# Top-k attention: thresholds and masks of one pair of heads applied inside the counting of the next

### Which function is being tuned?

```python
q = _l2norm(q)
k = _l2norm(k)
attn = jnp.einsum('bhnd,bhmd->bhnm', q, k) * scale
...
k_num = max(int(N * K_RATIO), 1)      # N = 1024, K_RATIO = 0.5
_, idx = jax.lax.top_k(attn, k_num)
...
attn = jnp.where(mask.reshape(attn.shape), attn, jnp.float32(-1000000000.0))
attn = jax.nn.softmax(attn, axis=-1)
out = jnp.einsum('bhnm,bhmd->bhnd', attn, v)
```

### What was edited?

- The masks are no longer made on `SROW` and turned over. Once a pair's thresholds are known, DVE splits each into two fp16 numbers, PE turns them into rows (16 small matmuls), and ACT copies these into two spare rows of the query operand; the key operand holds ones there. PE then computes the scores again with keys on partitions, already less the threshold (`rows_by_key`). ACT takes the exponential out of PSUM into one of four buffers `P2`, DVE multiplies it by "score >= 0" (`cut_off`), and PE multiplies with the values, four matmuls of 32 columns side by side. The transposes, the copies behind them and the barriers within a pair are gone.
- That work of pair r is done inside the counting rounds of pair r+1: three tiles in each of six rounds (one in the last). From the second round on, where there is such work, DVE counts 6 tiles and ACT 10. The last pair's 16 tiles follow alone.
- After the six rounds ACT counts once, at the middle between the 4th and the 5th largest score below the point; the threshold is the sum of two neighbours of the 8 (twice their middle). The last count at `MID` and the count at the threshold are gone. A row now has to end within 3.1 of the aim (7 possible counts; 8 before), and its half count has to be whole, or the bisection runs.
- The next pair's operands are split by head (`split_heads`) between the sum of bad rows and the reading of the flag.
- The softmax sums are one column of the value operand rather than a second block of 32, and are spread over partitions by four matmuls with a new constant `zsel` ahead of the reciprocals. Operand buffers `QS2` and `KS2` are doubled; 8 of an image's 26 stage barriers are gone.

```diff
+        P2 = [area(108 + 4 * i, 4) for i in range(4)]
...
-        BY_DVE = 7
-        AIM = 4.5
-        BY_ACT = 16 - BY_DVE
-        ACT_PASSES = (EVALS - 1) * BY_ACT + 16 + 16
+        AIM = 4.0
+        NEAREST = 3.1
+
+        def by_dve(r, e):
+            return 6 if r >= 1 and e >= 1 else 7
+
+        ACT_PASSES = [sum(16 - by_dve(r, e) for e in range(EVALS - 1)) + 16 for r in range(4)]
+        DVE_PASSES = [sum(by_dve(r, e) for e in range(EVALS - 1)) for r in range(4)]
+        FOURS = (0, 4, 8, 12, 14, 16)
+        EXPS = [range(3 * e, min(3 * e + 3, 16)) for e in range(6)]
+        MARGIN = 2.0 ** -22
...
-                            for j in range(8):
-                                last = nc.tensor.transpose(PS[:, 2 * (t % 2) + j // 4, (j % 4) * BLK:(j % 4 + 1) * BLK],
-                                                           SROW[:, t, j * BLK:(j + 1) * BLK], k("ident"))
+
+                def rows_by_key(r):
+                    for d in range(18):
+                        if d < 16:
+                            i, j = d // 8, d % 8
+                            if d == 0:
+                                pe.wait_ge(cut_placed, b * 4 + (r + 1))
+                                if r < 3:
+                                    pe.wait_ge(t2_free_act, b * (8 * 4) + (8 * r + 16))
+                                    pe.wait_ge(t2_free_dve, b * (8 * 4) + (8 * r + 16))
+                            if d >= 3:
+                                pe.wait_ge(p2_made, b * 64 + (16 * r + d - 2))
+                            for m in range(2):
+                                last = mm(PS[:, 2 + 2 * (d % 3) + m, :], KS2[r % 2][i][0:98, j * BLK:(j + 1) * BLK],
+                                          QS2[r % 2][i][0:98, chunk(m)], start=True, stop=True)
                             last.then_inc(x2_made, 1)
-                        if t >= 1:
-                            u = t - 1
-                            i, r = u // 8, u % 8
-                            pe.wait_ge(x2_free_act, b * (16 * 4) + (16 * pr + u + 1))
-                            pe.wait_ge(x2_free_dve, b * (16 * 4) + (16 * pr + u + 1))
-                            for j in range(8):
-                                last = mm(PS[0:64, 4 + 2 * i + r // 4, (r % 4) * BLK:(r % 4 + 1) * BLK],
-                                          VT2[:, j, 2 * pr + i, :], PT2[:, u % 2, j * BLK:(j + 1) * BLK],
-                                          start=(j == 0), stop=(j == 7))
+                        if d % 2 == 1 and d >= 3:
+                            i, j = (d - 2) // 8, (d - 2) % 8
+                            pe.wait_ge(p2_made, b * 64 + (16 * r + d - 1))
+                            for n in range(2):
+                                for m in range(2):
+                                    at = 64 * n + 32 * m
+                                    last = mm(PS[at:at + 32, i, :], VT2[:, j - 1 + n, 2 * r + i, :],
+                                              P2[(d - 3 + n) % 4][:, chunk(m)], start=(j == 1), stop=(j == 7))
                             last.then_inc(pv2_done, 1)
+
+                select(0)
+                for r in range(5):
+                    if r < 4:
+                        rows_by_query(r)
+                    if r >= 1:
+                        rows_by_key(r - 1)
+                    if r < 3:
+                        select(r + 1)
+                    if r < 4:
+                        if r == 3:
+                            pe.wait_ge(p2_made, b * 64 + 48)
+                        pe.wait_ge(bad_summed, b * 4 + (r + 1))
+                        mm(PS[0:1, 3, 0:1], BADSUM, k("mean")[:, 0:1], start=True, stop=True).then_inc(bad_total, 1)
+                        if r >= 1:
+                            pe.wait_ge(o2_taken, b * 4 + r)
+                        pe.wait_ge(cut_split, b * 4 + (r + 1))
+                        for t in range(16):
+                            last = mm(PS[96:98, t // 4, (t % 4) * BLK:(t % 4 + 1) * BLK], CUT[:, t, :], k("ident"),
+                                      start=True, stop=True)
+                        last.then_inc(cut_rows, 1)
...
+                for j in range(4):
+                    mm(PS[:, j, :], k("zsel"), O2[:, j // 2, chunk(j % 2)], start=True, stop=True).then_inc(z2_spread, 1)
...
-                            go(E2[:, t % 2, :], SROW[:, t, :], ACT.Exp).then_inc(e2_ready, 1)
...
-                            go(PT2[:, u % 2, 0:CH], PS[:, 2 * (u % 2), :], ACT.Copy).then_inc(x2_free_act, 1)
...
+                for r in range(5):
+                    if r < 4:
+                        for t in range(0, 16, 2):
+                            act.wait_ge(t2_made, b * (16 * 4) + (16 * r + t + 1))
+                            go(SROW[:, t, :].rearrange("p (m n) -> p m n", m=2), PS[:, 4:6, :], ACT.Copy,
+                               scale=float(D2) ** -0.5, accum_out=CNT[:, t:t + 1]).then_inc(t2_free_act, 1)
+                    for e in range(EVALS - 1):
+                        if r < 4:
+                            act.wait_ge(mid_ready, b * (4 * EVALS) + (EVALS * r + e + 1))
+                            for t in range(by_dve(r, e), 16):
+                                signs(t, MID, -1.0)
+                        if r >= 1:
+                            for d in EXPS[e]:
+                                act.wait_ge(x2_made, b * 64 + (16 * (r - 1) + d + 1))
+                                if d >= 4:
+                                    act.wait_ge(pv2_done, b * 32 + (8 * (r - 1) + (d - 4) // 2 + 1))
+                                go(P2[d % 4].rearrange("p (m n) -> p m n", m=2), PS[:, 2 + 2 * (d % 3):4 + 2 * (d % 3), :],
+                                   ACT.Exp, scale=float(D2) ** -0.5).then_inc(e2_made, 1)
+                    if r >= 1:
+                        take_rows(r - 1)
+                    if r < 4:
+                        for g in range(len(FOURS) - 1):
+                            act.wait_ge(four_ready, b * 20 + (5 * r + g + 1))
+                            for t in range(FOURS[g], FOURS[g + 1]):
+                                signs(t, FOUR, -2.0)
+                        if r < 3:
+                            split_heads(r + 1)
+                        act.wait_ge(cut_rows, b * 4 + (r + 1))
+                        act.sem_inc(wait_passed, 1)
+                        for i in range(2):
+                            last = go(QS2[r % 2][i][96:98, :].rearrange("p (m n) -> p m n", m=2), PS[96:98, 2 * i:2 * i + 2, :],
+                                      ACT.Copy)
+                        last.then_inc(cut_placed, 1)
...
+                def cut_off(r, tiles):
+                    for d in tiles:
+                        dve.wait_ge(e2_made, b * 64 + (16 * r + d + 1))
+                        e = P2[d % 4].rearrange("p (m n) -> p m n", m=2)
+                        v.scalar_tensor_tensor(e, PS[:, 2 + 2 * (d % 3):4 + 2 * (d % 3), :], 0.0, e,
+                                               ALU.is_ge, ALU.mult).then_inc(p2_made, 1)
...
+                def count(r, e):
+
+                    n = by_dve(r, e)
+                    for t in range(n):
+                        dve.wait_ge(dve_counted, b * sum(DVE_PASSES) + (counts[0] + 1))
+                        v.tensor_scalar(JUNK[counts[0] % 2], SROW[:, t, :], MID[:, t:t + 1], None, ALU.is_ge, ALU.add,
+                                        accum_out=CNT[:, t:t + 1]).then_inc(dve_counted, 1)
+                        counts[0] += 1
+                    if r >= 1 and e >= 1:
+                        cut_off(r - 1, EXPS[e - 1])
+                    dve.wait_ge(dve_counted, b * sum(DVE_PASSES) + (counts[0] + 2))
...
+                def largest_below(r):
+                    g = 1
+                    for n in range(17):
+                        if n < 16:
+                            if n >= 3:
+                                dve.wait_ge(best_made, b * 64 + (16 * r + n - 2))
+                            v.scalar_tensor_tensor(MK[n % 3], SROW[:, n, :], MID[:, n:n + 1], SROW[:, n, :],
                                                    ALU.is_ge, ALU.subtract, reverse1=True).then_inc(masked, 1)
-                        if t >= 1:
-                            dve.wait_ge(masked, b * 64 + (16 * pr + t))
+                        if n == 0:
+                            continue
+                        t = n - 1
+                        dve.wait_ge(masked, b * 64 + (16 * r + t + 1))
+                        dve.sem_inc(wait_passed, 1)
+                        v.max(BEST[:, t, :], MK[t % 3]).then_inc(best_made, 1)
+                        if t + 1 == FOURS[g]:
+                            a, g = FOURS[g - 1], g + 1
+                            dve.wait_ge(best_made, b * 64 + (16 * r + t + 1))
                             dve.sem_inc(wait_passed, 1)
-                            v.max(BEST[:, t - 1, :], MK[(t - 1) % 2]).then_inc(best_made, 1)
-                        if t == 8:
-
```

(161 more changed lines are left out.)

184 lines of the change are left out of this document (87 added, 97 removed).

### What does the profiler show before the change?

One profiled execution on the slowest core, in us unless ns is written; L12 is line 12 of the kernel. 1 busy time (PEld: TensorE's weight loads), 2 busy tenths in 40 slices (PEclk: granted clock), 3 DMA queues, 4 the chain that ended last, 5 costly groups with the idle time before them and its releaser, 6 DMA issues.

```text
span 11703.6 us, 151199 instructions
## 1 busy us (share of the span) xinstructions
PE 8326.0 (71%) x39528; PEld 3039.3 (26%) x39528; DVE 7408.8 (63%) x12675; ACT 5440.6 (46%) x7132; POOL 3380.1 (29%) x1519
## 2 busy tenths in 40 slices
PE   9889984236988998424698899842369889984236
PEld 3222222133322222213332222221333222222133
DVE  5367756774537775677453777567745377757774
ACT  2335545762233554576223455457622345545762
POOL 4635440000463544000046354400004635440000
PEclk8989996567898999666789899965678889996667
DMA  0000000000000000000000000000000000000000
GB/s 21 11 12 1 1 1 0 0 1 0 15 11 12 1 1 1 0 0 1 0 15 12 11 1 1 1 1 0 1 3 12 13 10 1 1 1 1 0 1 8
DMA packets 20500, 54.21 MB, mean 5 GB/s; under 512 B 6304, under 2 KB 6304, under 8 KB 18592
## 3 DMA queue, kind: packets, MB, share of 16 engines
q1 hardware_dynamic: 10656, 33.14, 0.9%
q10 hardware_dynamic: 9216, 12.60, 0.5%
HBM read 12.16 MB, written 8.39 MB: 2 GB/s over the span
## 4 chain that ended last, share of the span: by engine, by line
PE 61%; DVE 14%; issue 13%; ACT 5%; POOL 3%; DVEq 2%; ACTq 2%; DMA 1%; POOLq 0%; SPq 0%; PEldq 0%
PE PS L322 17%; PE PS L343 9%; PE PS L351 6%; DVE SM L1027 5%; PE PS L592 4%; ACT ARENA L856 3%; PE PS L307 3%; PE PS L583 2%; POOL ARENA L967 2%; PE PS L308 2%; DVE ARENA L1289 2%; PE PS L314 1%; PE PS L315 1%; PE PS L403 1%; PE PS L690 1%
## 5 line engine op out<-in xcount | busy, mean ns | idle before, releaser
L1027 DVE TENSOR_REDUCE SM<-PS 128x1 f32<-128x512 f32 x5120 | 3397.8, 688 | 1564.6 <-PE PS L343 955.5
L715 ACT ACTIVATE ARENA<-PS 128x1024 f32<-128x1024 f32 x2560 | 2615.3, 1023 | 3242.6 <-PE PS L351 1946.1
L991 POOL TENSOR_TENSOR ARENA<-ARENA 128x1024 f32<-128x1024 f32 x896 | 2112.7, 2358 | 2379.1 <-ACT ARENA L715 1837.1
L343 PE MATMUL PS<-ARENA 96*128 96x512 f16 x4096 | 1607.7, 404 | 325.5 <-DVE SM L1027 250.1
L322 PE MATMUL PS<-ARENA 128*32 128x512 f32 (+1 forms) x10240 | 1662.4, 615 | 68.2 <-ACT ARENA L715 61.1
L573 PE MATMUL PS<-K,SM 128*1 128x1 f32 x32 | 3.0, 164 | 2011.2 <-DVE SM L1318 2011.2
L967 POOL TENSOR_TENSOR ARENA<-ARENA 128x1024 f32<-128x1024 f32 x480 | 1128.1, 2350 | 1044.4 <-ACT ARENA L715 1020.7
L1001 POOL COPY ARENA<-X 128x512 f32<-128x512 f32 x32 | 19.4, 613 | 4399.7 <-DVEq L269 4266.7
L351 PE MATMUL PS<-ARENA 98*128 (+1 forms) x4096 | 1242.8, 386 | 7.6 <-DVE ARENA L1042 3.5
L856 ACT ACTIVATE ARENA<-ARENA 128x1024 f16<-128x1024 f32 x864 | 979.3, 1135 | 258.6 <-DVE ARENA L1269 181.4
L343 PEld LDWEIGHTS PS<-ARENA 96*128 (+1 forms) x4096 | 376.1, 97 | 2163.5 <-issue 1786.4
(11 more groups left out here) (258 smaller groups left out, 9897.0 us busy)
## 6 DMA issues: line engine op xcount, KB each, us to landing
ARENA<-XIN SPq DMA_DIRECT2D x192, 64.0 KB, 2.1
ARENA<-XIN ACTq DMA_DIRECT2D x192, 64.0 KB, 2.1
XIN<-x_dram SPq DMA_DIRECT2D x4, 2048.0 KB, 12.9
out_dram<-X SPq DMA_DIRECT2D x4, 2048.0 KB, 8.1
W<-weights_dram SPq DMA_DIRECT2D x1, 2211.5 KB, 8.1
K<-consts_dram SPq DMA_DIRECT2D x1, 1472.0 KB, 11.2
```

The costliest lines, as they stand in the source:

```text
L343: return mm(PS[:, t % 2, :], QS[h][0:96, bass.ds(col + r * BLK, BLK)], KS[h][0:96, chunk(m)], start=True, stop=True)
L715: go(P[s % 4].rearrange("p (i n) -> p i n", i=2), PS[:, 2 + 2 * (s % 2):4 + 2 * (s % 2), :], ACT.Exp, scale=scale).then_inc(L.p_ready, 1)
L991: nc.gpsimd.tensor_tensor(PSUMS[j % 3], P[2 * j % 4], P[(2 * j + 1) % 4], ALU.add).then_inc(L1.p_summed, 1)
L1027: v.tensor_reduce(MX[:, t // 8, t % 8:t % 8 + 1], PS[:, t % 2, :], AX.X, ALU.max).then_inc(L.tile_free, 1)
```

### What were the times without the change?

| what | before |
|---|---|
| time, median of 3 (lowest to highest) | 11712.85 us (11711.97 to 11724.69) |
| time of the profiled execution | 11705.15 us |
| its span | 11703.6 us |
| granted TensorE clock, mean | 0.827 |
| PE busy | 8326.0 us (71%) |
| DVE busy | 7408.8 us (63%) |
| ACT busy | 5440.6 us (46%) |
| POOL busy | 3380.1 us (29%) |

### What was predicted before the run?

The prediction took the top-k attention's pairs as a serial chain, every microsecond counting. 207 - 32 - 44 - 26 - 4 = 101 us an image, 404 us in all, gave 11310 us, range 11210 to 11440.

### Did it help?

Slower: a run takes 7.0% more time than it did.

The changed kernel takes 12541.65 us (median of 4, 12530.67 to 12548.5) against 11716.42 us before: ratio 1.070, 95% interval 1.068 to 1.072. It is slower by 825 us. 11310 us, a gain of 404 us, was forecast.

The account below looks back on a forecast made before the run.

Parts of the forecast that it names:

- the sum: Top-k attention: 207 us an image taken out of the chain, less 32, 44, 26 and 4 us given back, leaves 101 us.
- the serial way between the pairs: Maxima, threshold, flag, rows by 16 small matmuls and copies before the next scores: 11 us a pair net, 44 us an image.
- the way to the other side: A single bad row makes its pair run the bisection: 566 us, about 11880 us for one such pair; slower had chance 0.13.
- the rival: Bisection in a pair with a bad row: 26 x 16 x 1.36 = 566 us; slower had chance 0.13.
- The rounds: Counting rounds of pairs two to four: DVE sets 15.1 us against ACT's 14.7; 10.7 us a pair longer, 32 us an image.
- the last pair: Its 16 tiles run alone after the rounds, at DVE's 1.28 us each and a filling of some 5 us: 26 us an image.
- spreading the sums: Spreading the softmax sums in the top-k attention costs about 4 us an image.

### Why was the prediction wrong, and where it was right?

**The main cause.** The kernel became slower by 825 us because its fallback, a bisection over all 16 tiles of a pair of heads, ran twice, at some 614 us each; with the branch never taken the same kernel took 11302.3 us, 0.965 of before. The kernel before never took the branch in its 16 pairs. What takes it now is the new demand on a row's half count (half the sum of ACT's signs over the 1024 scores of the row), taken at the middle between the 4th and the 5th largest score below the point: it has to be a whole number. With that test alone marking rows the kernel took 12537.31 us, both bisections, and one of the two was started by a single mark among 2048 rows.

**The sum without the branch, right in part by luck.** The forecast of 11310 us was 8 us from what the kernel takes without the branch (11302.3 us), 413 us gained against 404. In the profiled executions the top-k attention with its operands (from the halving copy of the image to the reciprocals of the softmax sums) lasts 847 to 851 us an image before, and 740 to 745 us in the run without bisections. In the second image, ACT's timeline has its start before:

```profile
4713.18 3.62 ACT L823 ACTIVATE ARENA<-X 128x4096 f32<-128x4096 f32 x1 [3.59 <-DVEq L269]
```

and DVE's timeline its end, 848.9 us later:

```profile
5562.10 12.96 DVE L1399 RECIPROCAL ARENA<-XIN 128x1024 f32<-128x1024 f32 x2 [0.33 <-POOLq L269]
```

Without bisections ACT's timeline has the start

```profile
4608.03 3.62 ACT L858 ACTIVATE ARENA<-X 128x4096 f32<-128x4096 f32 x1 [3.58 <-DVEq L278]
```

and DVE's timeline the end, 744.6 us later:

```profile
5352.62 12.99 DVE L1471 RECIPROCAL ARENA<-PS 128x512 f32<-128x512 f32 x4 [2.27 <-PE PS L643]
```

The stretch gained 105.9 us an image in the mean, where the sum had 101 us: the prediction had made the serial way between the pairs longer than it is (further down). The rest of the program, which the sum left alone, took 8325.4 us against 8306.8 us, a loss of 4.7 us an image whose cause no run shows. The two misses offset each other, so the 101.2 us an image between the profiled spans, (11703.6 - 11298.7) / 4, agree with the forecast better than its terms do.

**Step that failed: the bisection, put at nothing in the sum.** The prediction named the way to the other side exactly (one bad row starts a bisection), left it out of its sum and gave it 0.13. It ran twice and cost 1239 us. For leaving it out the prediction had only that the kernel before ran none, and it said itself that this tells nothing of a new condition. It never asked how often the new condition meets a row. Before, the last count was taken at the threshold itself, which is one of the scores, with a tolerance: a sum of signs that missed its aim by one passed, so one equality more did no harm. Now the count is taken at the middle of two scores, and one score that reads as equal to it turns the half count into k + 0.5. There are 4 x 8 x 1024 = 32768 rows; a bad row in each of two pairs means a rate of the order of 6 in 100,000, and one is enough for 614 us. A saving of 404 us could not carry even one. The prediction's own price for one bisection said so; the chance should have been the chance of at least one hit in 32768 rows.

**Size of the rival: 566 us forecast, some 614 measured.** The prediction took 416 counts at 1.36 us. In the trace each count waits for a drain and follows the last after 1.38 us, and four small dependent operations close each step; a step of 16 takes 23.67 us, and 26 steps 615 us.

**Which condition.** The prediction named the narrower window (half count within 3.1 of the aim) and the demand for a whole half count together. The demand alone is enough: with the window's mark left out the kernel took 12537.31 us, both bisections. With the window alone marking rows it took 11923.74 us, one bisection, which looks like a share of the blame; but with the bound of that mark at 3.6 rather than 3.1 it took 11306.76 us. What fell outside was a half count of 3.5, itself a fraction. Every other row ends within 3 of the aim; whether the row with the 3.5 would have been 3 or 4 away without its fraction, no run shows.

**What a fractional count is.** A sum of 1024 signs is even unless an odd number of them read as zero, so a fraction means that some sign did. Adding 2^-25 (3e-8) to the doubled middle, with the window's bound widened to 4.1, cured both pairs and hit rows in five other pairs (14394.38 us). The failures thus follow the point at which ACT counts: they are coincidences of that point with a score, and each of the two points tried had its own. The likeliest form for the first point is that two neighbouring scores lie so close that their middle, in fp32, is one of them. No run here tells it from ACT's sign reading zero slightly beside the point. The Trainium skill, in "ScalarE: Activation LUTs", section "Step-by-step: what each stage is for", states that scale and bias are applied before the lookup as one fused multiply-add with a single rounding, and that a zero of the result is short-circuited to a constant of the function. By that, the value handed to the sign is zero only at exact equality, which speaks for the first form; no run here shows the single rounding by itself.

**The rounds: size right, engine wrong.** The prediction had DVE set the length of a counting round (15.1 us), with six counts of 1.36 us, three cuts and the interpolation. In the run without bisections, ACT's timeline of the third pair of the first image, in whose rounds the second pair's exponentials lie, has the first sign pass of each round, and an exponential that waited:

```profile
2183.67 1.15 ACT L887 ACTIVATE XIN<-ARENA 128x1024 f16<-128x1024 f32 x1 [2.29 <-DVE ARENA L1421]
...
2196.59 1.14 ACT L887 ACTIVATE XIN<-ARENA 128x1024 f16<-128x1024 f32 x1
...
2210.82 1.15 ACT L887 ACTIVATE XIN<-ARENA 128x1024 f16<-128x1024 f32 x1
...
2225.67 1.14 ACT L887 ACTIVATE XIN<-ARENA 128x1024 f16<-128x1024 f32 x1
...
2239.91 1.15 ACT L887 ACTIVATE XIN<-ARENA 128x1024 f16<-128x1024 f32 x1
...
2254.64 1.02 ACT L908 ACTIVATE ARENA<-PS 128x1024 f32<-128x1024 f32 x1 [1.29 <-PE PS L596]
2255.56 1.14 ACT L887 ACTIVATE XIN<-ARENA 128x1024 f16<-128x1024 f32 x1
```

The first five rounds take 12.9, 14.2, 14.9, 14.2 and 15.7 us, and ACT goes from its exponentials straight into the next round's signs: it is ACT that is full, with 13 passes from the second round on (busy 14.15 of the second round's 14.23 us), and where it waits (1.29 us) it waits for PE's scores. DVE's timeline in the same rounds, without the rows of 0.08 us in which the accumulator is read:

```profile
2214.45 1.27 DVE L1278 TENSOR_SCALAR_CACHE_REDUCE ARENA<-ARENA 128x1024 f16<-128x1024 f32 x1
2215.65 1.27 DVE L1278 TENSOR_SCALAR_CACHE_REDUCE ARENA<-ARENA 128x1024 f16<-128x1024 f32 x1
2216.85 1.27 DVE L1278 TENSOR_SCALAR_CACHE_REDUCE ARENA<-ARENA 128x1024 f16<-128x1024 f32 x1
2218.05 3.48 DVE L1258 SCALAR_TENSOR_TENSOR ARENA<-PS,ARENA 128x1024 f32<-128x1024 f32 x3
2221.45 0.16 DVE L1285 TENSOR_SCALAR ARENA<-ARENA 128x6 f32<-128x6 f32 x1
2222.27 0.17 DVE L1287 TENSOR_SCALAR ARENA<-ARENA 128x10 f32<-128x10 f32 x1 [0.66 <-ACT XIN L887]
...
2267.01 0.17 DVE L1287 TENSOR_SCALAR ARENA<-ARENA 128x10 f32<-128x10 f32 x1 [2.08 <-ACT XIN L887]
...
2270.93 2.47 DVE L1330 SCALAR_TENSOR_TENSOR XIN<-ARENA 128x1024 f32<-128x1024 f32 x2
```

DVE's counts follow each other every 1.20 us, not 1.36: the rows' 1.27 us overlap, and the accumulator's read hides. Three cuts take 3.48 us. DVE then waits 0.66 to 2.08 us for ACT's last sign. The six rounds of this pair, to the first mask of the maxima at 2270.93 us, take 87.3 us against 78.2 before; 10.7 us more was forecast, 9.1 measured (10.8 in the second pair, 9.9 in the fourth). The prediction's working has two slips that change little: 78.2 us over six rounds is 13.0 and not 13.1 us, and five rounds of 2.1 us are 10.5 and not 10.7 us.

**The serial way to the next pair, and the last pair.** Before, a pair took 47.1 us for maxima and threshold and 28.0 us for head split and scores. The prediction put the way from the maxima to the next pair's counting at 11 us a pair longer, 44 us an image. ACT's timeline of the third pair has the end of that way:

```profile
2333.34 1.93 ACT L922 ACTIVATE ARENA<-PS 2x1024 f16<-2x1024 f32 x2 [8.61 <-PE PS L626]
2335.29 1.02 ACT L896 ACTIVATE ARENA<-PS 128x1024 f32<-128x1024 f32 x1
...
2353.35 1.15 ACT L887 ACTIVATE XIN<-ARENA 128x1024 f16<-128x1024 f32 x1 [2.13 <-DVE ARENA L1421]
```

From the first mask of the maxima to ACT's first copy of the next scores it takes 64.4 us (2270.93 to 2335.29), with the next pair's head split now in it, and to the next count 82.4 us. That is 7.3 us more than 47.1 + 28.0 = 75.1 us; the first two pairs take 79.8 and 85.3 us. The last pair takes 59.9 us from its first mask to DVE's first cut, against 47.1 us. Together this is some 35 us an image where 44 was forecast, the term that was sized worst. The last pair's 16 tiles begin with that cut:

```profile
2501.27 4.63 DVE L1258 SCALAR_TENSOR_TENSOR ARENA<-PS,ARENA 128x1024 f32<-128x1024 f32 x4 [10.19 <-ACT ARENA L908]
```

From there to the reciprocals at 2529.83 us it takes 28.6 us, where 26 and another 4 for spreading the sums were forecast; DVE cuts four tiles in some 4.6 us and waits for ACT's exponentials in between.

### What carries over to other kernels?

A guard that falls back to a slow path is priced per program, not per row: multiply the chance that one row trips it by all rows, and set the product against the whole saving. When a change moves or tightens such a guard, look first for the inputs that meet it by coincidence of rounding (here a count at the middle of two neighbours, with equality making a half), and keep the tolerance that the old guard had, with a rule for what to pick in the tolerated case. Such a repair was not run here; the run with the window's mark alone and its bound at 3.6 (11306.76 us) shows only what time it would leave to win. And a count of instructions in the profile (832 = 2 x 26 x 16) tells at once that a branch was taken, and how often, before any theory on engines.

### What did the runs show that was not expected?

- Adding 2^-25 to the doubled middle moved the fractional counts from two pairs to five others, out of 16: at the two points tried, coincidences of this kind hit at least 2 and 5 of 32768 rows, some 6 and 15 in 100,000.
- DVE's counting pass with an accumulator over 128x1024 fp32 is recorded at 1.27 us and the accumulator's read at 0.08 us, yet passes start every 1.20 us when nothing stands between them; with a drain between them they start every 1.38 us. A sum of recorded durations overstates the first by 13%.
- Two bisections leave PE idle for over 600 us each, at a granted clock of 0.51 from 7631 to 8290 us in the first; the pair that follows it takes 173.4 us, as an undisturbed one does (173.2 us).
